# Routing places computed inside the delta-rule block, the expert bias added per slot by VectorE, and two images scaled by ScalarE

### What is the reference?

```python
logits = x2 @ router_w                      # x2: layer-normed tokens
probs = softmax(logits); top_p, top_e = top_k(probs, 2)
order = argsort(flat_e)                     # rows grouped by expert
xd = x2[st]
for e in range(8):
    h += where(se == e, gelu(xd @ w_in[e] + b_in[e]), 0)
for e in range(8):
    y += where(se == e, h @ w_out[e] + b_out[e], 0)
out = zeros.at[st].add(y * sp[:, None])     # and the residual is added
```

### What does the change do?

Three parts. Image 3's projection, residual and norm statistics, the logits of images 0 to 2, their ranks, counts and row numbers, and GpSimd's number tables move into the delta block, in a new order of its list. The output bias of images 0 to 2 is no longer multiplied on TensorE: a DMA broadcasts the bias rows to all partitions at the start of `back`, and VectorE adds the expert's row as it takes a slot's result from PSUM, two slots behind; ScalarE no longer copies it. At the end ScalarE multiplies the returned rows of images 1 and 2 by their gates, VectorE adds whole 128x512 tiles, and image 0 is combined and stored before image 3.

```diff
-        LAST = ("O24 O20 O21 O22 O23 e2 P0 a0 K2 O34 O30 O31 O32 O33 P1 n2 q2 e3 l0 a1 K3 R2 X0 r2 x0 P2 n3 q3 a2 l1 "
-                "R3 r3 X1 x1 l2 X2 x2")
+        LAST = ("O24 O20 O21 O22 O23 e2 P0 a0 K2 O34 O30 O31 O32 O33 P1 n2 q2 e3 l0 a1 K3 R2 X0 r2 x0 P2 n3 l1 a2 X1 x1 "
+                "G0 G1 q3 R3 r3 l2 X2 x2 P3 k1 G2 C0 k2 C1 a3 y0")
...
-            for n in range(NB - 1):
+            for n in range(NB):
                 lead.rnorm(pool, n)
+                if n == 1:
+                    lead.numbers(pool, lane_p[ON_POOL][:, :].bitcast(mybir.dt.int32), signals.s_count, signals.s_base)
...
+            def ranked(last):
+
+                dve.wait_ge(signals.s_lg, last + 1)
+                tiles = slice(0, 2 * NT) if last == 1 else slice(last * NT, (last + 1) * NT)
...
+                rank_logits(nc, dve, signals.s_rank, 5 * (last - 1),
...
+            def count(part):
+
+                tiles = (slice(0, J - NT), slice(J - NT, J))[part]
+                pe.wait_ge(signals.s_sel, part + 1)
+                here = p_count[:, tiles.start * E:tiles.stop * E], causal[:, 0:P], lead.sel[:, tiles, :]
+                if part == 0:
+                    mm(*here, start=True, stop=True, skip_group_check=True)
+                for j in range(tiles.start, tiles.stop):
+                    mm(p_count[:, (j + 1) * E:(J + 1) * E], causal[:, P:2 * P],
+                       lead.sel[:, j:j + 1, :].to_broadcast([P, J - j, E]), start=False, stop=True, skip_group_check=True)
+                if part == 1:
+                    mm(*here, start=False, stop=True, skip_group_check=True).then_inc(signals.s_cum, 1)
...
+            sp.dma_start(bias_rows[:, :, :], b_dn.unsqueeze(0).to_broadcast([P, E, C])).then_inc(sg.s_bdr, 16)
...
-            for n in (DENSE, *range(DENSE)):
+            for n in (0, DENSE, *range(1, DENSE)):
                 store(n)
...
+            def y_out(i, e):
+
+                if i == 0:
+                    dve.wait_ge(sg.s_bdr, 16)
+                dve.wait_ge(sg.s_sy, i + 1)
+                TT(ys[i][:, :], pG[:, 0:C], bias_rows[:, bass.ds(e, 1), :].rearrange("p o c -> p (o c)"), ALU.add
+                   ).then_inc(sg.s_syo, 1)
...
+            def combine_scaled(n):
+
+                for k in range(TOP):
+                    dve.wait_ge(sg.s_scaled, TOP * (n - 1) + k + 1)
+                    last = TT(h3[n], h3[n], yg[n][:, :, TOP - 1 - k, :], ALU.add)
+                    if k == 0:
+                        last.then_inc(sg.s_comb, 1)
+                        dve.wait_ge(sg.s_comb, n + 1)
+                last.then_inc(sg.s_out, 1)
...
-            for i in range(SLOTS):
-                weights_copied(i, expert)
+            expert = {0: load_expert(0)}
+            for i in range(SLOTS + 2):
+                if i < SLOTS:
+                    weights_copied(i, expert[i])
                 if i + 1 < SLOTS:
-                    expert = load_expert(i + 1)
-                x_out(i)
+                    expert[i + 1] = load_expert(i + 1)
+                if i < SLOTS:
+                    x_out(i)
+                if i >= 2:
+                    y_out(i - 2, expert[i - 2])
                 if i < len(GROUPS):
                     y_rows(i)
-                if i == 5:
+                if i == 6:
                     gates()
-                if 11 <= i < 11 + NB:
-                    add_bias(i - 11)
-            for e in range(EARLY, E):
+                if i == 11:
+                    add_bias()
+            for e in range(EARLY, E - 1):
                 add(e)
-            for n in range(DENSE):
-                combine(n)
+            combine(0)
+            add(E - 1)
+            for n in range(1, DENSE):
+                combine_scaled(n)
...
+            def scaled(n):
+
+                sc.wait_ge(sg.s_gate, 1)
+                sc.wait_ge(sg.s_yg[n], 16)
+                for k in range(TOP):
+                    for t in range(NT):
+                        y = yg[n][:, t, TOP - 1 - k, :]
+                        last = A(y, y, ACT.Copy, scale=gate_k[:, k, n * NT + t:n * NT + t + 1])
+                    last.then_inc(sg.s_scaled, 1)
...
-            for i in range(SLOTS + 1):
-                if i < SLOTS:
-                    h_hidden(i)
-                if i >= 1:
-                    y_out(i - 1)
-                if 8 <= i < 8 + NB:
-                    gates_turned(i - 8)
+            for i in range(SLOTS):
+                h_hidden(i)
+                if i == 8:
+                    gates_turned()
...
-                if 8 <= i < 8 + NB:
-                    turn_gates(i - 8)
-                if 10 <= i < 10 + NB:
-                    of_bias(i - 10)
+                if i == 8:
+                    turn_gates()
+                if i == 10:
+                    of_bias()
```

More of the change, by code:

```diff
@@ L114, in tower @@
         middle.close()
-        back(nc, NB, shared, tiles, lead, loads, signals, out)
+        back(nc, NB, shared, tiles, lead, loads, signals, b_dn, out)
 class Loads:
@@ L383, in slots_of, with rank_logits @@
     return (TOP * (NB - 1) * T - E) // P + E
+def rank_logits(nc, dve, stepped, before, p_of, logits, gt, eq, first, rank):
+    ALU, AX = mybir.AluOpType, mybir.AxisListType
+    TT, many = nc.vector.tensor_tensor, logits.shape[1]
+    mine = logits.unsqueeze(3).to_broadcast([P, many, E, E])
+    theirs = logits.unsqueeze(2).to_broadcast([P, many, E, E])
+    nc.vector.tensor_copy(logits, p_of).then_inc(stepped, 1)
+    dve.wait_ge(stepped, before + 1)
+    TT(gt, theirs, mine, ALU.is_gt)
+    TT(eq, theirs, mine, ALU.is_equal).then_inc(stepped, 1)
+    dve.wait_ge(stepped, before + 2)
+    TT(eq, eq, first[:, :, :].unsqueeze(1).to_broadcast([P, many, E, E]), ALU.mult).then_inc(stepped, 1)
+    dve.wait_ge(stepped, before + 3)
+    TT(gt, gt, eq, ALU.add).then_inc(stepped, 1)
+    dve.wait_ge(stepped, before + 4)
+    nc.vector.tensor_reduce(rank, gt, AX.X, ALU.add).then_inc(stepped, 1)
+    dve.wait_ge(stepped, before + 5)
 class LeadIn:
@@ L410, in __init__ @@
         self.xn = [self.rows[:, n, :, 0:C] for n in range(NB - 1)] + [tokens(piece(other, 3))]
+        self.tiles_routed = J = (NB - 1) * NT
+        sizes = [J * E, NB * NT * E, J * E, J * E, E * J, slots_of(NB) * E, E, E, TOP * J]
+        spare = [other[:, 4 * NT * C + sum(sizes[:i]):4 * NT * C + sum(sizes[:i + 1])] for i in range(len(sizes))]
+        by_expert = lambda t: t.rearrange("p (a e) -> p a e", e=E)
+        self.lg, self.rank, self.sel, self.number = (by_expert(t) for t in spare[0:4])
+        self.thr, self.slot = spare[4].rearrange("p (e a) -> p e a", e=E), by_expert(spare[5])
+        self.tiles_of, self.begin = spare[6], spare[7]
+        self.row_of = spare[8].bitcast(mybir.dt.uint32).rearrange("p (k a) -> p k a", k=TOP)
         self.stats, self.mv = sb("m_stats", [P, NT, 6]), sb("m_mv", [P, NB, NT, 2])
@@ L441, in project, with logits @@
         last.then_inc(self.s_wo, 1)
+    def logits(self, pe, n, bank, at_, done):
+        pe.wait_ge(self.s_xT, n + 1)
+        for t in range(NT):
+            for c in range(CT):
+                last = self.nc.tensor.matmul(bank[:, (at_ + t) * E:(at_ + t + 1) * E],
+                                             self.xT[n][:, c, t * P:(t + 1) * P], self.tiles["wr"][:, c, :],
+                                             start=(c == 0), stop=(c == CT - 1))
+        last.then_inc(done, 1)
     def turn(self, pe, n, bank):
@@ L486, in weigh, with numbers @@
                                      ).then_inc(self.s_ow, 1)
+    def numbers(self, pool, scratch, counted, ready):
+        g_, J, slots = self.nc.gpsimd, self.tiles_routed, self.slot.shape[1]
+        first, second = scratch[:, 0:J * E], scratch[:, J * E:2 * J * E]
+        third, fourth = scratch[:, 2 * J * E:(2 * J + slots) * E], scratch[:, (2 * J + slots) * E:(2 * J + slots) * E + J]
+        g_.iota(first, [[0, E], [P, J]], base=0, channel_multiplier=0).then_inc(counted, 1)
+        g_.iota(second, [[0, J], [1, E]], base=1, channel_multiplier=0).then_inc(counted, 1)
+        g_.iota(third, [[1, slots], [0, E]], base=0, channel_multiplier=0).then_inc(counted, 1)
+        g_.iota(fourth, [[TOP * P, J]], base=slots + 1, channel_multiplier=TOP).then_inc(counted, 1)
+        pool.wait_ge(counted, 4)
+        g_.tensor_copy(self.number, second.rearrange("p (a e) -> p a e", e=E)).then_inc(ready, 1)
+        g_.tensor_copy(self.rows[:, :, :, C:C + 1], fourth.rearrange("p (n a o) -> p n a o", a=NT, o=1)
+                       ).then_inc(ready, 1)
+        g_.tensor_copy(self.thr, first.rearrange("p (e a) -> p e a", e=E)).then_inc(ready, 1)
+        g_.tensor_copy(self.slot, third.rearrange("p (s e) -> p s e", e=E)).then_inc(ready, 1)
     def rnorm(self, pool, n):
@@ L1797, in normed @@
                 lead.normed(dve, n)
+            def ranked(last):
+                dve.wait_ge(signals.s_lg, last + 1)
+                tiles = slice(0, 2 * NT) if last == 1 else slice(last * NT, (last + 1) * NT)
```

(97 more changed lines are left out.)

88 lines of the change are left out of this document (31 added, 57 removed).

### What does the profiler show before the change?

How to read it: one execution, slowest core, us unless ns; L and a number is a source line. 1 busy time by engine, 2 the same in 40 slices (tenths; PEclk the granted TensorE clock), 3 DMA queues, 4 the chain that set the end, 5 groups by cost and what they waited for, 6 DMA issues and landing times. The chain is left out here.

```text
span 597.1 us, 9108 instructions; the slowest of 8 cores (582.8 to 597.1 us)
## 1 busy us (share of the span) xinstructions
PE 485.7 (81%) x3536; PEld 354.8 (59%) x3536; DVE 352.9 (59%) x783; ACT 202.2 (34%) x357; POOL 200.6 (34%) x233
## 2 busy tenths in 40 slices
PE   9999968989998889786955568766888967689994
PEld 7776646656665656564743124435676846579783
DVE  6152586656598447938799845852535546346325
ACT  0024312512442153233555387740001122115340
POOL 0200100115331801131547989980000023824330
PEclk9998699989999788997867678987989875989997
DMA  5702000100000000000124435407091000251114
GB/s 141 185 1 54 2 0 7 50 1 19 1 2 1 19 0 2 19 0 1 53 37 106 93 66 121 143 36 142 2 298 37 2 1 19 89 168 63 45 63 176
DMA packets 57530, 33.75 MB, mean 57 GB/s; under 512 B 39647, under 2 KB 53873, under 8 KB 57425
## 3 DMA queue, kind: packets, MB, share of 16 engines
q1 hardware_dynamic: 55780, 29.05, 18.1%
q0 software_dynamic: 1488, 4.08, 1.9%
q10 hardware_dynamic: 221, 0.06, 0.1%
HBM read 22.28 MB, written 12.88 MB: 59 GB/s over the span
## 5 line engine op out<-in xcount | busy, mean ns | idle before, releaser
L58 POOL TENSOR_TENSOR idle_pool<-idle_pool 1x1 f32<-1x1 f32 x14 | 4.8, 342 | 206.9 <-DVE ln_mv L874 205.3
L908 DVE TENSOR_TENSOR att<-p_ab,causal 128x768 f32<-128x768 f32 x32 | 30.4, 950 | 30.6 <-PE p_ab L1290 30.5
L1290 PE MATMUL p_ab<-feats 64*128 64x256 f32 (+1 forms) x256 | 31.0, 363 | 7.1 <-DVE att L908 7.1
L1290 PEld LDWEIGHTS p_ab<-feats 64*128 64x128 f32 x256 | 23.0, 194 | 18.8 <-DVE att L908 9.3
L1225 PE MATMUL p_c<-idle_pe 128*128 128x256 f32 x120 | 30.2, 393 | 0.0
L2229 POOL DMA_INDIRECT scr_rows_of_tokens<-m_y_of_slot,m_y_row_of x19 | 18.4, 966 | 34.7 <-ACT m_y_of_slot L2462 34.7
L1130 ACT ACTIVATE fsq<-p_ab,sqscale 128x1024 f32<-128x1024 f32 x16 | 17.8, 1115 | 35.7 <-PE p_ab L1271 35.7
L1938 PE MATMUL p_d<-head_then_expert_weights,qkv_of_images 128*128 128x512 f32 x36 | 23.5, 738 | 5.6 <-ACT qk_causal_then_lead_in L1838 5.3
L1831 ACT ACTIVATE head_then_expert_weights<-qkv_of_images,head_sum 128x256 f32<-128x256 f32 x64 | 26.3, 497 | 0.0
L1225 PE MATMUL p_ab<-idle_pe 128*128 128x256 f32 x96 | 25.8, 431 | 0.0
L1424 PE MATMUL p_pair<-xT,w 128*128 128x256 f32 x96 | 24.6, 409 | 0.9 <-ACT xT L1191 0.7
(11 more groups left out here) (356 smaller groups left out, 1226.3 us busy)
## 6 DMA issues: line engine op xcount, KB each, us to landing
head_then_expert_weights<-in_w_in SPq DMA_DIRECT2D x1, 2048.0 KB, 10.6
head_then_expert_weights<-in_w_dn SPq DMA_DIRECT2D x1, 2048.0 KB, 16.2
xin<-in_x SPq DMA_DIRECT2D x12, 132.0 KB
xin<-in_x SPq DMA_DIRECT2D x24, 65.0 KB
scr_rows_of_slots<-scr_rows_of_slots SPq DMA_DIRECT2D x3, 516.0 KB, 5.2
scr_lanes_k<-d_kk_of_chunks SPq DMA_DIRECT2D x3, 512.0 KB, 2.6
f_slots_then_y_of_images<-scr_rows_of_tokens SPq DMA_DIRECT2D x3, 512.0 KB, 4.9
f_slots_then_y_of_images<-scr_rows_of_slots SPq DMA_DIRECT2D x2, 645.0 KB, 7.5
```

What stands on the lines that cost most here:

```text
L908: nc.vector.tensor_tensor(att[:, w % 2, :, :], psc[:, :, 0:T + P], causal[:, :].unsqueeze(1).to_broadcast([P, 2, T + P]), ALU.mult).then_i ...
L1290: last = mm(psc[:, i, cols], feats[rows, 1, PAIR_OF[w], keys], feats[rows, 0, PAIR_OF[w], queries], start=True, stop=True)
```

### How fast was the old version?

| | before |
|---|---|
| median of 3 runs | 597.04 us |
| the profiled execution | 598.9 us, its slowest core's span 597.1 us |
| spans of the cores | 582.8 to 597.1 us, clock 0.888 to 0.910 |
| busy share of the span | PE 81%, DVE 59%, ACT 34%, POOL 34% |
| delta block's last instruction | 488.1 us |
| `back` | 488.4 us to the end, 109 us |

### What happened to the run time?

Faster: a run takes 1.2% less time than it did.

| | before | after |
|---|---|---|
| median | 596.62 us (4 runs) | 591.26 us (4 runs, 586.81 to 595.8) |
| ratio after to before | | 0.9876, 95% interval 0.9829 to 0.9923 |
| the profiled execution | 598.9 us | 590.5 us |
| spans of the cores | 582.8 to 597.1 us | 575.8 to 588.7 us |

The kernel is faster by 1.2% by the ratio, 7.4 us of 596.62, and by 5.4 us by the medians of all runs, where 11 us were forecast. (The ratio goes by fast runs alone; one of the four runs after the change was a slow one, in which one die's cores are over 1% longer at a lower clock.) The time lies inside the forecast range by 0.2 us. On another chip the changed kernel had 0.9926 (0.9879 to 0.9973), about 4.4 us. Whole times wander by several us from run to run, so the parts are read from the traces.

The account below looks back on a forecast made before the run. Routing and the standstill were taken to bound the first slot, TensorE the slots, VectorE's adds the end. 6.5 + 4 - 1 + 1.5 = 11 us less gave 586.3 us, between 581.0 and 591.5.

Parts of the forecast that it names:

- routing: Between delta block and first slot: routing moved beside the norms of images 1 to 3; scatter and first slot 6.5 us sooner.
- dropped bias matmuls: In the slots: images 0 to 2 each lose 0.22 + 1.06 us of TensorE work and some 0.15 us; about 4 us.
- VectorE's copy: In each slot VectorE gains a copy of about 0.45 us; costs perhaps 1 us in first five slots and at gates.
- the end: After the last dense expert: four plain adds replace twelve weighted ones, 3.0 us at best, about half taken back; 1.5 us.
- how early the rows get their numbers: Before the slots: old durations laid on the new list give row numbers near 496 us, first scatter near 497.
- that all of this reaches the first slot: At the start of the slots: scatter, the standstill behind it and the first slot all come about 6.5 us sooner.
- The strongest way to the other side: VectorE's queue paces all 19 slots at 2.4 us, not 1.97, costing 8 us; standstill stays; about 599 us; slower 0.03.

### Why was the prediction right in direction and too large in size?

The forecast was 11 us less (586.3 us); the time is 591.26 us after 596.62, 5.4 us less by the medians of all runs, 7.4 us by the ratio of 0.9876. The direction held, and of the four terms of the sum (6.5 us from routing, 4 from dropped bias matmuls, 1 back for VectorE's copy, 1.5 at the end) the second and the last did too. The first was 3 us too large and the third 1.7 us too small. That the time still fell inside the range, whose end was 591.5, was partly luck.

**Main cause of the gain.** The routing of images 0 to 2 moved beside the delta block, so that TensorE starts image 3's dense experts earlier. The event from which all cores are timed here is VectorE's add that makes image 3's attention output in the delta block. With the routing alone the cores ended 3.3 us sooner after it (110.85 for 114.1 us, median of the four cores of the die that has no standstill on "remote"), and the kernel had 0.9868 of the time before (0.980 to 0.9935). The whole change brings 6.05 and 6.55 us by that measure in its two profiles: 3.5 from the earlier start, 4.15 from dropped bias matmuls, 2.7 back for VectorE's copy, 1.4 from the end, together 6.35.

**Right: how early the rows get their numbers.** Row numbers were forecast near 496 us and a first scatter near 497; core 1 had 495.39 and 496.71, 0.75 us of which is an earlier start of that core. Laying the old durations on the new list worked, with 19.8 us from image 3's attention output to the row numbers instead of 27.0.

**Wrong: that all of this reaches the first slot.** The prediction said the scatter, the standstill of VectorE and ScalarE behind it and the first slot come 6.5 us sooner together. On the undisturbed die the first slot came 3.5 us sooner (44.65 us after the event for 48.15). What releases it there is TensorE's chain of five dense experts, which after the change runs without a gap from image 3's logits to the first slot. That chain moved by 3.6 us, since image 3's normed rows still wait for the end of the block: VectorE writes them at 495.99 us on core 1, after the row numbers (495.39). With the scatter held back by 2.6 us, by a needless operation on GpSimd ahead of it, the first slot stayed (44.4 us), and with one expert fewer ahead of it, it came at 41.85 us. The error came from reading one core: the page shows the slowest, and its standstill of 9.9 us on "remote" was taken for a part of the program. It stood on the four cores of one die; the four others had none, and on them the dense chain and the scattered rows ended within about 1 us of each other: the chain last or level on three, the rows last on one, where TensorE waited 1.04 us for them. Once the rows came 6.4 us sooner, only the chain's 3.6 us were left to gain. On the disturbed die the forecast step was nearer the truth: the first slots there had stood at 49.2 to 54.7 us and came to 45.3 to 48.2, and the median end of its cores came 7.4 us sooner (111.5 for 118.8). As the kernel's time is that of its slowest core, this also counts.

The Trainium skill, page "Perfetto Trace Analysis", section "Optimization Strategy", advises to take the gaps of the engine one optimizes for and find the semaphore behind each. Here that engine is TensorE. On core 7 before the change it has no gap from image 3's logits (503.18 us) to the first slot (524.29), so nothing there waits for the scattered rows; on core 1 the same stretch has the standstill. The trace agrees.

**Right: the bias matmuls.** About 4 us were forecast for gates and bias of three images; without them and with ScalarE copying, the stretch from the first slot to TensorE's end was 53.25 us instead of 57.4, so 4.15.

**Mis-sized: VectorE's copy.** The forecast gave it 1 us; it costs 2.7. The mechanism was the one named: VectorE comes close to its limit in the first slots and at the gates. But the estimate counted how full VectorE was (1.5 of 1.97 us a slot), and what matters is the order of its queue. The copy of the result waits for the product (6.0 us of waits in 28 us), and the row-number work and the gates stand behind it and ahead of the copy of the turned rows, on which TensorE depends. The slots concerned took 2.41 to 2.80 us for 1.98. With the result copied by ScalarE, and the output bias of images 0 to 2 left out, all of them took 1.98 again, and the kernel had 0.9794 (0.972 to 0.9868) of the time before.

Part of a VectorE slot is not in the busy sum: ahead of most copies of the turned rows stand some 0.23 us in which VectorE is idle though its input is there. In the chain of core 1 after, most of that is its own sequencer at L2453, the line that loads the number of the next slot's expert:

```profile
537.73 0.19 DVEq L2453
```

**Right: the end.** 1.5 us were forecast; from TensorE's end to the core's end it took 7.25 us instead of 8.6, and 8.6 again with only the end put back. On the slowest core of the profiled execution that gain was absent (9.4 us), as ScalarE got its returned rows 2.75 us after TensorE's end (582.01 for 579.26).

**The strongest way to the other side** (VectorE sets the pace of all slots at 2.4 us, the standstill stays put) came true for a few slots only. Four of the 18 distances between slots were 2.41 to 2.80 us; from the eighth slot on they were within 0.1 us of 1.98, except the two where image 3's gates and bias go through TensorE (2.20 and 3.18).

### What carries over to other kernels?

Read the start of a stage on a core that is not the slowest as well, and ask there which of its inputs comes last; an input brought forward gains nothing beyond the point where another comes last: here the rows came 6.4 us sooner, the dense chain 3.6 us, and the first slot 3.5 us. When an operation moves to another engine, look less at that engine's busy share than at what will stand behind the new wait in its queue: here a 0.42 us copy cost 2.7 us over 19 slots because it waits for a product and the next copy that TensorE needs waits behind it. Where run-to-run spread is as large as the parts, a ladder of kernels with one part each, read in the trace from a common event, separates parts of 1.4 to 4 us that whole times do not.

### What did the runs show of the hardware?

- VectorE and ScalarE can stand still while GpSimd scatters, for a wait that the trace lays to "remote": up to 9.9 us before the change, 7.9 and 8.4 us in the two profiles after. In all eight profiles these rows are on cores of one die, 0 to 3 in seven and 4 to 7 in one. On the slowest core before the change it ends 0.55 us after the fetch of the scattered rows is issued (521.47 for 520.92). With the scatter held back by 2.6 us, two cores of that die had their first slot at 51.5 and 50.8 us after the event, 48.8 being the longest without that. What it is was not found; in the window of that standstill no packets of the instruction queues are listed, so the profile gives no sign of code loading.
- pow on GpSimd grows with the elements of a partition: 0.72 us for 2, 2.99 for 16, 8.06 for 48, about 0.16 us for each further element.
- One indirect scatter of 128 rows follows the other on GpSimd every 1.24 us (0.97 busy and 0.27 between), so that twelve take 15 us however early they start.
